# Moving the inverse deviation behind the router and reordering four images' work on one core

## The edit

The product of the centred tokens with the inverse deviation is dropped. Instead the centred tokens are turned and split, the logits are multiplied by the inverse deviation before the router's bias is added, and a second copy of the gates is multiplied by it for the weighing of the experts. q and k of image 3, the turned tokens of images 1 and 2, the turned results of image 0 and their copy, and the last score tile of image 3 stand elsewhere in the order, and so do a score tile of image 3's maxima, the gap exponentials of images 0, 1 and 2 and some of image 2's and 3's work in the tail. ScalarE weighs pairs 1 and 3 of image 2 in 16 pieces of 128x64 each, which VectorE did before in one instruction a pair.

```diff
 SECOND = [("st0", 1), ("st1", 1), ("st2", 1), ("q", 2), ("st3", 1), ("k", 2), ("st4", 1), ("st5", 1),
-          ("uT", 0), ("mx0", 2), ("st6", 1), ("mx1", 2), ("st7", 1), ("mx2", 2)]
-
-THIRD = [("s0", 0), ("mx3", 2), ("s1", 0), ("po", 1), ("mx4", 2), ("s2", 0), ("q", 3), ("s3", 0), ("mx5", 2),
-         ("k", 3), ("s4", 0), ("mx6", 2), ("s5", 0), ("uT", 1), ("mx7", 2), ("s6", 0), ("s7", 0),
+          ("uT", 0), ("mx0", 2), ("st6", 1), ("mx1", 2), ("st7", 1), ("mx2", 2), ("q", 3)]
+
...
+THIRD = [("s0", 0), ("mx3", 2), ("s1", 0), ("k", 3), ("po", 1), ("s2", 0), ("mx4", 2), ("s3", 0), ("mx5", 2),
+         ("s4", 0), ("mx6", 2), ("s5", 0), ("uT", 1), ("mx7", 2), ("s6", 0), ("s7", 0),
...
 FOURTH = [("st0", 2), ("st1", 2), ("mx2", 3), ("st2", 2), ("st3", 2), ("mx3", 3), ("st4", 2), ("st5", 2), ("wT", 0),
-          ("st6", 2), ("st7", 2), ("rt", 0), ("mx4", 3)]
+          ("st6", 2), ("mx4", 3), ("st7", 2), ("rt", 0)]
...
-SIXTH = [("st0", 3), ("st1", 3), ("st2", 3), ("st3", 3), ("yT", 0), ("st4", 3), ("st5", 3), ("wT", 1), ("st6", 3),
+SIXTH = [("st0", 3), ("st1", 3), ("st2", 3), ("st3", 3), ("st4", 3), ("st5", 3), ("wT", 1), ("yT", 0), ("st6", 3),
          ("st7", 3), ("rt", 1)]
...
-EIGHTH = [("s0", 3), ("s1", 3), ("s2", 3), ("s3", 3), ("yT", 1), ("s4", 3), ("s5", 3), ("wT", 2), ("s6", 3),
-          ("rt", 2), ("s7", 3), ("e0", 2)]
-TAIL = [("e1", 2), ("e2", 2), ("wT", 3), ("e3", 2), ("rt", 3), ("e0", 3), ("e1", 3), ("e2", 3), ("e3", 3)]
+EIGHTH = [("s0", 3), ("s1", 3), ("s2", 3), ("s3", 3), ("yT", 1), ("s4", 3), ("wT", 2), ("s5", 3), ("s6", 3),
+          ("s7", 3), ("rt", 2), ("e0", 2)]
+TAIL = [("e1", 2), ("e2", 2), ("e3", 2), ("wT", 3), ("rt", 3), ("e0", 3), ("e1", 3), ("e2", 3), ("e3", 3)]
...
+        def weighed(b, g):
+
+            if b == 2 and g % 2:
+                return s_prod_act, g // 2 + 1
+            return s_prod, (T // 2) * b + (g // 2 if b == 2 else g) + 1 - (2 if b == 3 else 0)
...
-            family, at = {"mx": s_mx, "st": s_p1, "s": s_p2, "e": s_prod}[name[:-1]], int(name[-1])
-            return family, (T // 2 if name[0] == "e" else T) * b + at + 1
+            family, at = {"mx": s_mx, "st": s_p1, "s": s_p2, "e": None}[name[:-1]], int(name[-1])
+            return weighed(b, at) if family is None else (family, T * b + at + 1)
...
-            pool.wait_ge(s_w, B)
...
-                    pool.wait_ge(s_prod, (T // 2) * b + g + 1)
+                    pool.wait_ge(*weighed(b, g))
...
-                pe.wait_ge(s_w, b + 1)
-                w_flat = wn[:, :, :].rearrange("p t c -> p (t c)")
+                pe.wait_ge(s_cen2, b + 1)
+                w_flat = cen2[:, :, :].rearrange("p t c -> p (t c)")
...
-            def add_experts(b, t, n, where, last):
-
-                for e in range(n):
+            def add_experts(b, t, which, where, last):
+
+                for e in which:
                     mm = pe.matmul(where, prod[:, t, e].rearrange("p h c -> p (h c)"), ident[:, :],
-                                   start=False, stop=(last and e == n - 1))
+                                   start=False, stop=(last and e == which[-1]))
...
+            project_qk("q", 3)
 
 
             scores2(0, 0)
             weigh_pair1(1, 6)
             max_scores(2, 3)
             scores2(0, 1)
+            project_qk("k", 3)
             project_out(1)
-            max_scores(2, 4)
             scores2(0, 2)
             weigh_pair2(0, 0)
-            project_qk("q", 3)
+            max_scores(2, 4)
             scores2(0, 3)
             max_scores(2, 5)
-            project_qk("k", 3)
...
+            max_scores(3, 4)
...
             route(0)
-            max_scores(3, 4)
...
-            y_transposed(0)
             scores1(3, 4)
             weigh_pair1(3, 2)
             scores1(3, 5)
             w_transposed(1)
+            y_transposed(0)
...
+            w_transposed(2)
             scores2(3, 5)
-            w_transposed(2)
             scores2(3, 6)
+            scores2(3, 7)
+            route(2)
             weigh_pair2(3, 4)
-            route(2)
-            scores2(3, 7)
...
             experts(2, 2)
+            experts(2, 3)
 
             pe.wait_ge(s_oT, B)
             pe.wait_ge(s_tk2, 3)
             pe.wait_ge(s_gt, 3)
             start_sums(2, range(4), acc1)
-            pe.wait_ge(s_prod, (T // 2) * 2 + 1)
-            add_experts(2, 0, E, acc1[:, 0:P], False)
             w_transposed(3)
-            experts(2, 3)
+            pe.wait_ge(*weighed(2, 0))
+            add_experts(2, 0, range(E // 2), acc1[:, 0:P], False)
             route(3)
+            add_experts(2, 0, range(E // 2, E), acc1[:, 0:P], False)
             experts(3, 0)
             experts(3, 1)
             experts(3, 2)
             for t in range(1, 4):
                 pe.wait_ge(s_half, (T // 2) * 2 + t)
-                add_experts(2, t, E // 2, acc1[:, t * P:(t + 1) * P], t == 3)
+                add_experts(2, t, range(E // 2), acc1[:, t * P:(t + 1) * P], t == 3)
                 if t == 2:
                     gates_transposed(3)
...
+            def weigh_experts(b, g):
+
+                buf = filled(act, f"e{g}", b)
+                act.wait_ge(s_gr, b + 1)
+                act.wait_ge(s_half, (T // 2) * (b - 1) + g + 1)
+                for h in range(2):
+                    for e in range(E):
+                        last = act.activation(prod[:, g, e, h, :], buf[:, h, e * C:(e + 1) * C], ACT.Copy,
+                                              scale=gate_r[b % 2][:, 2 * g + h, e:e + 1])
+                last.then_inc(s_prod_act, 1)
...
+            round_q(3)
 
             exp2(0, 0)
             copy_agg(1)
             exp2(0, 1)
+            round_k(3)
             exp2(0, 2)
-            round_q(3)
             exp2(0, 3)
-            round_k(3)
...
+            exp2(1, 0)
             gap_exp(0)
-
-            exp2(1, 0)
             copy_agg(2)
             exp2(1, 1)
             exp2(1, 2)
...
-            for j in range(1, 4):
+            for j in range(1, 6):
                 exp1(3, j)
+            round_w(1)
             result(0)
-            exp1(3, 4)
-            exp1(3, 5)
-            round_w(1)
             exp1(3, 6)
             exp1(3, 7)
+
+            exp2(2, 0)
             gap_exp(1)
-
...
-                if j == 5:
+                if j == 4:
                     round_w(2)
-                if j == 6:
-                    gap_exp(2)
+            gap_exp(2)
             copy_att2(3)
             copy_gates(2)
+            weigh_experts(2, 1)
             round_w(3)
+            weigh_experts(2, 3)
             gap_exp(3)
             copy_gates(3)
...
-            act.wait_ge(s_sums, 4)
...
-            def normalize2(b):
-                dve.wait_ge(s_cen2, b + 1)
-                dve.wait_ge(s_rs2, b + 1)
-                dve.tensor_tensor(wn[:, :, :], cen2[:, :, :], wide(sm2[:, 3, :], C), ALU.mult).then_inc(s_w, 1)
...
-                parts = buf[:, 0, 0:2 * T * E].rearrange("p (t a e) -> p t a e", a=2, e=E)
-                dve.tensor_tensor(lg_1[:, :, :], parts[:, :, 0, :],
+                dve.wait_ge(s_rs2, b + 1)
+                dve.tensor_tensor(lg_2[:, :, :, :].rearrange("p t a e -> p t (a e)"),
+                                  buf[:, 0, 0:2 * T * E].rearrange("p (t n) -> p t n", t=T),
+                                  wide(sm2[:, 3, :], 2 * E), ALU.mult).then_inc(s_lg, 1)
+                dve.wait_ge(s_lg, b + 1)
+                dve.tensor_tensor(lg_1[:, :, :], lg_2[:, :, 0, :],
                                   rb_all[:, :].unsqueeze(1).to_broadcast([P, T, E]), ALU.add).then_inc(s_lg1, 1)
-                dve.wait_ge(s_lg1, b + 1)
-                dve.tensor_tensor(lg[:, :, :], parts[:, :, 1, :], lg_1[:, :, :], ALU.add).then_inc(s_lg, 1)
-                dve.wait_ge(s_lg, b + 1)
+                dve.wait_ge(s_lg1, 2 * b + 1)
+                dve.tensor_tensor(lg[:, :, :], lg_2[:, :, 1, :], lg_1[:, :, :], ALU.add).then_inc(s_lg1, 1)
...
                 dve.tensor_tensor(own[:, 0:T, :], pick1[:, :, :], pick2[:, :, :], ALU.add).then_inc(s_gate, 1)
+                dve.wait_ge(s_gate, b + 1)
+                dve.tensor_tensor(gate_r[b % 2][:, :, :], own[:, 0:T, :], wide(sm2[:, 3, :], E), ALU.mult).then_inc(s_gr, 1)
...
                 if g == 0:
-                    dve.wait_ge(s_gate, b + 1)
+                    dve.wait_ge(s_gr, b + 1)
...
                 if b == 3:
-                    dve.wait_ge(s_sums, g + 1)
-                gates = gate[b % 2][:, 2 * g:2 * g + 2, :].unsqueeze(3).to_broadcast([P, 2, E, C])
+                    dve.wait_ge(s_sums, g + 2)
+                gates = gate_r[b % 2][:, 2 * g:2 * g + 2, :].unsqueeze(3).to_broadcast([P, 2, E, C])
...
+            split_q(3)
             row_max(2, 3)
             tokens1(1)
+            split_k(3)
+            stats_of_1(1)
             row_max(2, 4)
-            stats_of_1(1)
-            split_q(3)
             normalize1(1)
             row_max(2, 5)
```

(53 more changed lines are left out.)

## The program it belongs to

```python
# step 1: attention over positions, 32-channel q, k, v (1x1 convolutions)
q, k, v = wq @ xf, wk @ xf, wv @ xf
att = softmax(einsum('bmi,bmj->bij', k, q), axis=2)
x = x + wo @ einsum('bij,bmj->bmi', att, v)
# step 2: t are the 1,024 tokens of 64 channels; self attention of the normalized tokens
t = tokens(x)
u = ln(t)                                   # (t - mean) / sqrt(var + 1e-5)
t = t + softmax(u @ u.T) @ u
# step 3: 8 experts, the best 2 weighed
w = ln(t)
p = softmax(w @ router_w + router_b)
top_p, top_i = top_k(p, 2);  top_p /= sum(top_p)
t = t + sum over the 2 of top_p * (w @ expert_w[i] + expert_b[i])
```

## The kernel as it stood

| what | value |
|---|---|
| time, median of 3 runs | 206.97 us (206.75 to 207.73) |
| the profiled execution | 206.87 us |
| span of its trace | 204.8 us |
| TensorE (PE) busy | 190.6 us, 93% |
| VectorE (DVE) busy | 142.6 us, 70% |
| ScalarE (ACT) busy | 108.1 us, 53% |
| GpSimd (POOL) busy | 62.9 us, 31% |
| chain that ended last | PE 63%, DVE 23%, POOL 6%, ACT 2% |

### Its profile

One profiled execution on the slowest core, in us unless ns is written; L12 is line 12 of the kernel. 1 busy time (PEld: TensorE's weight loads), 2 busy tenths in 40 slices (PEclk: granted clock), 3 DMA queues, 4 the chain that ended last, 5 costly groups with the idle time before them and its releaser, 6 DMA issues.

```text
span 204.8 us, 2988 instructions
## 1 busy us (share of the span) xinstructions
PE 190.6 (93%) x1093; PEld 96.8 (47%) x1093; DVE 142.6 (70%) x359; ACT 108.1 (53%) x172; POOL 62.9 (31%) x79
## 2 busy tenths in 40 slices
PE   7989999999999899998989999799999999798993
PEld 2668644464434334543443544253444324386782
DVE  2889666778747894694588865628795361998990
ACT  3765845458845466564376556466563865301010
POOL 8384000003000300012003479700369860026170
PEclk9999999999999999999999999999999999999999
DMA  3890000000000000000000000010000001000022
GB/s 114 200 165 0 3 0 0 2 2 3 0 0 0 3 0 0 0 0 3 0 2 0 3 2 0 18 34 0 3 0 0 3 11 42 0 3 0 0 54 51
DMA packets 3502, 3.69 MB, mean 18 GB/s; under 512 B 2208, under 2 KB 2464, under 8 KB 3488
## 3 DMA queue, kind: packets, MB, share of 16 engines
q1 hardware_dynamic: 3248, 3.45, 7.5%
q10 hardware_dynamic: 240, 0.05, 0.1%
HBM read 2.45 MB, written 1.05 MB: 17 GB/s over the span
## 4 chain that ended last, share of the span: by engine, by line
PE 63%; DVE 23%; POOL 6%; issue 3%; ACT 2%; DMA 1%; SPq 0%; DVEq 0%; POOLq 0%
PE acc L499 20%; PE ring L563 9%; PE ring L474 6%; DVE rowmax L1136 6%; PE ring L492 6%; PE ring L610 3%; POOL sm L372 3%; PE acc L640 2%; PE ring L536 2%; DVE prod L1275 2%; PE ring L547 2%; PE ring L483 2%; DVE stats L1169 2%; PE ring L447 2%; DMA xin<-in_x 1%
## 5 line engine op out<-in xcount | busy, mean ns | idle before, releaser
L372 POOL TENSOR_TENSOR sm<-sm,minus_half 128x8 f32<-128x8 f32 x8 | 15.8, 1974 | 115.8 <-DVE sm L1179 115.8
L920 ACT ACTIVATE prob<-ring,shift 128x1024 f32<-128x1024 f32 x32 | 35.5, 1111 | 23.7 <-PE ring L563 23.3
L1136 DVE TENSOR_REDUCE rowmax<-ring 128x1 f32<-128x1024 f32 x32 | 38.0, 1219 | 12.5 <-PE ring L474 12.4
L917 ACT ACTIVATE prob<-ring 128x1024 f32<-128x1024 f32 x32 | 32.0, 1023 | 19.6 <-PE ring L492 19.5
L499 PE MATMUL acc<-prob,u 128*64 128x512 f32 x128 | 31.2, 606 | 0.4 <-ACT prob L920 0.4
L499 PE MATMUL acc<-prob,val 128*64 128x512 f32 x128 | 31.0, 605 | 0.0
L474 PE MATMUL ring<-qst,kst 96*128 96x512 f32 x64 | 21.9, 429 | 1.2 <-DVE rowmax L1136 0.8
L1275 DVE TENSOR_TENSOR prod<-ring,gate 128x1024 f32<-128x1024 f32 x16 | 19.3, 1220 | 5.1 <-PE ring L610 4.0
L492 PE MATMUL ring<-kst,qst 98*128 98x512 f32 x64 | 21.1, 422 | 0.4 <-DVE rowmax L1136 0.4
L563 PE MATMUL ring<-zsw,zst 64*128 64x512 f16 x64 | 19.4, 376 | 0.0
L563 PE MATMUL ring<-zst,zsw 64*128 64x512 f16 x64 | 19.2, 376 | 0.0
(11 more groups left out here) (160 smaller groups left out, 319.7 us busy)
## 6 DMA issues: line engine op xcount, KB each, us to landing
xin<-in_x SPq DMA_DIRECT2D x6, 256.0 KB, 5.0
out<-ob SPq DMA_DIRECT2D x6, 128.0 KB, 2.3
xin<-in_x SPq DMA_DIRECT2D x4, 128.0 KB, 2.8
e_in<-in_L_ffn_expert_w SPq DMA_DIRECT2D x2, 128.0 KB
out<-ob SPq DMA_DIRECT2D x4, 64.0 KB, 2.0
eb_in<-in_L_ffn_expert_b SPq DMA_DIRECT2D x8, 2.0 KB
wo<-in_L_conv_wo SPq DMA_DIRECT2D x2, 8.0 KB, 2.2
r_in<-in_L_ffn_router_w SPq DMA_DIRECT2D x2, 2.0 KB
```

Source lines behind the costliest of these rows:

```text
L372: pool.tensor_tensor(sm[:, 3, :], sm[:, 2, :], minus_half[:, :], ALU.pow).then_inc(s_rs, 1)
L917: act.activation(prob1[:, j % DEEP, :], flat(filled(act, f"st{j}", b)), ACT.Exp).then_inc(s_p1, 1)
L920: act.activation(prob2[:, j % DEEP, :], flat(filled(act, f"s{j}", b)), ACT.Exp, bias=shift[:, :], accum_out=rsum2[b % 2][:, j:j + 1]).then ...
L1136: dve.tensor_reduce(rowmax[:, tile:tile + 1], flat(filled(dve, f"mx{tile}", b)), AX.X, ALU.max).then_inc(s_mx, 1)
```

## A guess before measuring

TensorE was taken to bound the kernel through the four images, and image 3's routing the tail. 1.7 us off the images plus 2.3 us off the tail made 4.0 us off 206.97, so 203.0 us, range 200.6 to 205.8.

## On the chip

Faster: a run takes 0.78% less time than it did.

The changed kernel took 205.83 us in the median of 7 runs (204.34 to 206.15) against 206.97 us, 1.1 us less. The ratio over all these runs is 0.9922, 95% interval 0.9904 to 0.9939; the two medians alone give 0.9945. It is faster, by about 0.8%, but by little more than a quarter of the 4.0 us that were predicted. The seven times are of two sizes, and the mean granted clock of TensorE goes with them: 204.34 and 204.35 us at 1.0 and 0.997, and 205.41 to 206.15 us at 0.990 to 0.992. The profile after is of a run at 1.0 (204.34 us, span 202.6 us), so it is to be set against the 206.87 us of before: 2.5 us less, 2.2 us of it in the span.

A forecast was written before the change was run, and what follows sets the result against it.

The forecast's parts named there:

- The wait of 1.0 us of k of image 3: Through the four images: k waits for q's ring buffer; q placed four uses earlier; part of 1.7 of 2.3 us gained.
- The 1.7 us off the four images: TensorE's waits of 1.3 us for GpSimd's residual and 1.0 us for q's buffer: 1.7 of 2.3 us gained.
- The 2.3 us off the tail: Image 3's routing about 3 us earlier; 1.3 to 2.8 us left after ScalarE's last pair, 2.3 taken.
- the 3 us that were predicted: Tail: image 3's routing could start about 3 us earlier, with the deviation moved behind the router.
- the 0.13 to 0.22 us estimated: ScalarE's weighing of image 2: each 64-column piece 0.13 to 0.22 us, 16 per pair, 2.1 to 3.5 us a pair.
- the prediction's own range: Tail: 1.3 to 2.8 us left of the 3, with ScalarE's pairs at 2.1 to 3.5 us each.

## Looking back

### Why the prediction was wrong in size

203.0 us was predicted, a gain of 4.0 us, and 205.83 us measured, a gain of 1.1 us. The direction was right: at full clock the kernel took 204.34 us, 2.5 us less than before, as TensorE came through the four images 1.4 us sooner and the tail took 0.8 us less of the span. Of the 2.9 us that are missing, about half, 1.5 us, is a cost that was not in the sum at all: the loss of clock behind a new wait (205.83 against 204.34 us at full clock), which came in 8 of 14 runs. The other half is the tail, put at 2.3 us and measured at 0.8 us. A third step, the order of q and k of image 3, turned out the reverse of what was said, and other gains made up for it.

Over 14 runs the changed kernel took 204.3 to 204.4 us six times, at a mean clock of 0.997 or more, and 205.4 to 206.2 us eight times, at 0.989 to 0.992. With filler matmuls, whose results nobody reads, in its three longest idle stretches it took 204.2 to 204.4 us in all four runs, at 0.999 or 1.0, though at full clock its span is the same without them (202.6 against 202.5 us). Four runs are few, but the traced fall says the same. So this loss is the distance between the 2.5 us of a run at full clock and the 1.1 us of the median. Which of the two sizes a median shows was chance: in a second set of seven runs, only three of them at the lower clock, it was 204.43 us.

The place of the fall is traced in one run at the lower clock; for the other seven it is inferred from their time and mean clock. The wait does not always bring a fall: six of the 14 runs had none, and with VectorE weighing all pairs of image 2, where the wait is 1.7 us too, seven of ten had none. Nor is it the only place: with that stretch alone filled one run of four was still at 0.992, and with the old order of q and k, where the wait is not there, one of three; where those lost it stays open. The kernel before kept a clock of 0.997 or more in 21 of 22 runs, with its longest waits between 30 and 170 us at 1.3 and 1.0 us. The Trainium skill, "TensorE: Matmul & The Clock Gate", section "What's actually happening", says that the default state is throttled and that activity releases the throttle; the trace agrees, with 1.00 and 0.50 as the levels before and behind the idle stretch.

**The wait of 1.0 us of k of image 3, counted as gained in part: the reverse.** That wait went, but the new one of 1.71 us is longer. With the old order of q and k put back in the changed kernel it took 203.34 and 203.42 us at full clock, 1.0 us less than with the new one. The prediction looked only for a wait behind q's old buffer and not at what VectorE then does ahead of the next row maximum.

**The 1.7 us off the four images: 1.4 us, in part by other waits.** In the traces the turn of image 2's attention starts 1.37 us earlier (160.49 against 161.86 us); call such a distance TensorE's lead. So the number came near by luck: a loss that was not foreseen and gains that were not counted almost cancel. The turned result of image 0 no longer waits for GpSimd; TensorE gains 1.0 us of the 1.3 us there (its lead grows from 0.33 to 1.36 us between the maximum rows of image 3 and the routing of image 1). About 0.9 us was lost at 72 us. And 1.2 us that were not counted were gained where the lead goes from -0.89 us at the maximum rows of image 2 to 0.33 us at those of image 3. Two waits of the kernel before are gone between them, that of the turn of image 0's tokens for the product, and that of image 2's output projection for ScalarE's copy. The copy stood behind the gap exponential of image 0, which began only at 101.78 us, and an exponential behind that; now that exponential goes first, at 100.38 us. The two lines of the kernel before:

```profile
PE ring L586 <- DVE wn L1220: 0.6, 1, 0.6
PE ring L536 <- ACT agg L925: 0.5, 1, 0.5
```

**The 2.3 us off the tail: 0.8 us.** The mechanism was right up to the router. Image 3's logits start 4.2 us earlier (184.71 against 188.92 us), of which 2.8 us come from the tail, near the 3 us that were predicted. With the deviation put back ahead of the turn and all else kept, the kernel took 209.2 us at the best, slower than the kernel before; in a traced run of 210.74 us TensorE waited 4.4 us for the product over three images, and its clock fell twice. With 1.5 us taken off for each fall it would still take some 207.7 us, an estimate, so the new orders and ScalarE's pairs need the moved deviation to pay at all.

What came behind the router gave the lead back in two ways that ended within 0.2 us of each other. First, ScalarE's 16 pieces took 3.39 us a pair, 0.21 us each, at the upper end of the 0.13 to 0.22 us estimated. By the prediction's own range, 2.8 us left at 2.1 us a pair and 1.3 us at 3.5 us, that leaves some 1.4 us in place of 2.3, an estimate, so this term was sized too small. The first expert block of image 3 waited 0.95 us for the last of these pieces and started only 1.87 us earlier, and the sums and the gates' turn follow it on TensorE. Still, the pairs earn: with VectorE weighing all of image 2 the kernel took about 205.2 us at full clock, 0.9 us more.

Second, and with no term in the prediction's sum, VectorE's chain from the first logits to the gates grew from 4.2 us (188.92 to 193.13) to 6.0 us (184.71 to 190.69). The multiplication of the logits is 0.3 us of it; the rest is two small operations that took 0.72 and 1.17 us, where others of the same chain and shape or size take 0.16 to 0.24 us, and that ended just behind GpSimd's halvings (its additions of the two halves of a weighed pair), at 185.76 and 187.96 us against 185.68 and 187.93 us. With VectorE weighing all of image 2 the halvings fall otherwise, and so does the delay: there the first of the two took 1.21 us and ended at 187.41 us, behind a halving that ended at 187.32 us, and the second, with GpSimd idle, took 0.17 us. What the end would gain without these two delays alone was not tried, as ScalarE's way ends at the same time. The last 0.2 us went to the second multiplication, of the gates, ahead of image 3's weighing: the last expert block then waited 0.3 us for the first weighed pair.

### What to carry to other kernels

A wait of TensorE can have two prices: its own length, and slower work behind it, which here cost 1.5 us behind a wait of 1.71 us. After a reorder, look at TensorE's single idle stretches and not only at the sum of its waits, take more than one run, and try fillers where a stretch cannot be closed. And when a product is moved off a chain, follow the chain to its end: here the lead of 2.8 us met ScalarE's last pair and VectorE's waits beside GpSimd, and 0.8 us were left.

### What was not expected of the hardware

Behind a wait of 1.71 us the granted clock stood at half from about 73 us until behind 76 us in one traced run of the changed kernel and at full throughout in another. The mean clock of a run, 0.99 or 1.0, goes with its time: 1.5 us lie between the two.

A small operation of VectorE with both inputs in SBUF stood for up to 1.17 us while GpSimd added two halves from SBUF, and then ended within 0.1 us of it, where one with an input from PSUM at 184.71 us took 0.29 us beside a halving. The Trainium skill, "SBUF — State Buffer", section "Who interferes with whom", says that an operation of VectorE with two SBUF inputs contends with a GpSimd instruction that reads SBUF, that the port pair they share is an exclusive lock, and that the order of issue decides which of them blocks. The ends in this trace agree with it, and so do two other runs. With VectorE weighing all of image 2, the addition of 128x64 met a halving that had begun 0.16 us before it and took 1.21 us, and the operation of 128x8, with GpSimd idle, took 0.17 us. With the deviation put back ahead of the turn the latter, with GpSimd idle again, took 0.17 us too. Its share in the end time stays open.
